# Convolution and mixture of experts on a graph: choice of experts, experts and output moved into the edge loop

### What does this kernel compute?

```python
x = x + conv(bfp_quantize(layernorm_channels(x)), bfp_quantize(w)) + bias
t = to_tokens(x)                                    # M = 50176 tokens of 64
xf = layernorm(t)
h = (xf @ W_gat).reshape(M, 4, 4)                   # 4 heads, 4 values
src, dst = edges + self loops
e = leaky_relu(a_src[src] + a_dst[dst], 0.2)
ee = exp(e - segment_max(e, dst))
alpha = ee / segment_sum(ee, dst)[dst]
agg = segment_sum(h[src] * alpha, dst) + b_gat
scores = (layernorm(agg) * gamma + beta).reshape(M, 4, 4).mean(1)
topk_s, topk_i = top_k(scores, 2)
w = softmax(topk_s)
for ei in range(4):
    g = where(topk_i == ei, w, 0).sum(-1)
    out += g * (gelu(xf @ W1[ei] + b1[ei]) @ W2[ei] + b2[ei])
return from_tokens(t + out)
```

### What does the change do?

Blocks of nodes stand in the edge list by ascending number of units, so that the j-th block to come is complete after a group known beforehand (`FULL_AFTER`). VectorE computes rank, start and order of the blocks when the edges are sorted. After that group, `choose` computes the gates of the block's 1,024 nodes, and four expert steps follow at fixed groups (`STEP_AT`): two `up` matmuls and two `down` matmuls of 512 tokens, eight matmuls of 128 columns that spread the gate over the channels, and on VectorE a multiply and an add into the residual. The output of a block is written in 16 pieces. In 135 of the 137 groups, one or two steps are due once the first block is complete; four are due behind the last group. The matmuls that turned the one-hot matrix are replaced: the targets' low bits are turned once, stored to DRAM, loaded to all partitions per group, and ScalarE forms `relu(1 - abs(...))`. `x1_d` and `t_d` change layout, the loops are unrolled in full, and the last stage is deleted.

```diff
+FULL_AFTER = [-(-((j + 1) * MAX_UNITS // NB) // UG) for j in range(NB)]
+STEP_AT = [FULL_AFTER[j] + e * (FULL_AFTER[j + 1] - FULL_AFTER[j]) // EXPERTS if j + 1 < NB else NG for j in range(NB) for e in range(EXPERTS)]
...
+                L(dve.scalar_tensor_tensor(out=end_b[:], in0=units_b[:], scalar=float(TWIN), in1=lane[:, 0:NB], op0=ALU.mult, op1=ALU.add))
+                L(dve.tensor_tensor(smaller, across(end_b[:], NB), down(end_b[:], NB), ALU.is_lt))
+                L(dve.tensor_reduce(rank_b[:], smaller, AX.X, ALU.add))
+                L(dve.tensor_tensor(smaller, smaller, across(units_b[:], NB), ALU.mult))
+                L(dve.tensor_reduce(start_b[:], smaller, AX.X, ALU.add))
...
+                def load_lo(g):
+                    if g >= LO_BUFS:
+                        sp.wait_ge(s["lo_gap_ready"], g - LO_BUFS + 1)
+                    sp.dma_start(lo_rows[:, g % LO_BUFS, :],
+                                 lo_d[g * G:(g + 1) * G, :].rearrange("(k t) l -> k (t l)", k=1).broadcast_to([P, G * P])).then_inc(lo_loaded[g % LO_BUFS], 16)
...
+                    sp.wait_ge(s["weighted"], (j + 1) * EXPERTS)
+                    for p in range(PIECES):
+                        h, at = p // (PIECES // 2), p % (PIECES // 2) * PIECE
+                        sp.dma_start(out_pieces[bass.ds(places[p], 1), bass.ds(rows[p], 1)].rearrange("b k c n -> (b k c) n"),
+                                     X1[h * CH:(h + 1) * CH, j % X_BUFS, at:at + PIECE]).then_inc(x_out[j % X_BUFS], 16)
...
+                def lane_match(g):
...
+                    act.activation(lo_gap[:], lo_rows[:, g % LO_BUFS, :], ACT.Abs, bias=lane_no[:], scale=-1.0).then_inc(s["lo_gap_ready"], 1)
...
+                    act.activation(lo_hot_t[:].rearrange("p t e -> p (t e)"), lo_gap[:], ACT.Relu, bias=ones[:, 0:1], scale=-1.0).then_inc(s["lo_hot_t_ready"], 1)
...
-                        mm = pe.transpose(A[:, j // 4, (j % 4) * P:(j % 4 + 1) * P], lo_hot[:, k, half * G // 2 + j, :], ident[:])
...
+                def up(j, e):
...
+                    for h in range(2):
+                        a = slice(h * CH, (h + 1) * CH)
+                        mm = pe.matmul(A[:, h, :], w1s[a, e, :], T[a, j % 2, :], start=True, stop=True)
...
+                def down(j, e):
...
+                    for h in range(2):
+                        mm = pe.matmul(A[h * CH:(h + 1) * CH, 2, :], w2s[:, e, :], hid[:, h, :], start=True, stop=True)
+                    mm.then_inc(s["expert_done"], 1)
+                    if e == 0:
+                        pe.wait_ge(s["gate_ready"], j + 1)
+                    if v:
+                        pe.wait_ge(s["weighted"], v)
+                    for q in range(HI // 2):
+                        for h in range(2):
+                            mm = pe.matmul(A[h * CH:(h + 1) * CH, 3, q * P:(q + 1) * P], gate[:, j % 2, h * (HI // 2) + q, e:e + 1].broadcast_to([P, CH]),
+                                           ident[:], start=True, stop=True)
+                    mm.then_inc(s["gate_spread"], 1)
...
+                for g in range(NG):
+                    due = steps_due(g)
+                    scatter(g, range(0, PAIRS // 2))
+                    for step in due[0:1]:
+                        up(*step)
+                    scatter(g, range(PAIRS // 2, PAIRS))
+                    if g + 2 < NG:
+                        pick_dst(g + 2, 0)
+                    for step in due[0:1]:
+                        down(*step)
+                    for step in due[1:2]:
+                        up(*step)
+                    if g + 2 < NG:
+                        pick_dst(g + 2, 1)
+                    for step in due[1:2]:
+                        down(*step)
...
+                def choose(j):
+
+                    here = acc[:, bass.ds(block_at(dve, j), HI), :]
...
+                    for _ in range(3):
+                        L(dve.tensor_tensor(fit, inv, inv, ALU.mult))
+                        L(dve.scalar_tensor_tensor(out=fit, in0=fit, scalar=-0.5, in1=var, op0=ALU.mult, op1=ALU.mult))
+                        L(dve.scalar_tensor_tensor(out=inv, in0=fit, scalar=1.5, in1=inv, op0=ALU.add, op1=ALU.mult))
...
+                    dve.tensor_tensor(gate[:, j % 2], rank[:], wide(one[:, :, 1:2], EXPERTS), ALU.mult).then_inc(s["gate_ready"], 1)
+
+                def weigh_expert(j, e):
...
+                    L(dve.tensor_tensor(A[:, 3, :], plain[:, v % 2], A[:, 3, :], ALU.mult))
+                    dve.tensor_tensor(mixed, mixed, A[:, 3, :], ALU.add).then_inc(s["weighted"], 1)
...
+                for g in range(NG):
+                    late_steps = steps_due(g - 1)[1:2] if g else []
+                    if g + 2 < NG:
+                        one_hots(g + 2)
+                    for j, e in late_steps:
+                        weigh_expert(j, e)
+                    if g + 1 < NG:
+                        pick_damp(g + 1)
                     add_up(g)
...
+                    if g + 1 < NG:
+                        weigh(g + 1)
+                        spread_out(g + 1)
+                    for j, e in steps_due(g)[0:1]:
+                        weigh_expert(j, e)
+                    for j in gates_due(g):
+                        choose(j)
+                for j, e in steps_due(NG - 1)[1:2] + steps_due(NG):
+                    weigh_expert(j, e)
```

More of the change, by code:

```diff
@@ L101 @@
 EXPERTS, HID = 4, 128
[L102 to L109, removed]
+HALF_BLK = BLK // 2
+PIECE = 64
+ROOT_BITS = 0x5F3759DF
+PIECES = BLK // PIECE
+IMAGE_PIECES = HGT * WID // PIECE
+IMAGE_MUL, IMAGE_SHIFT = 1338, 16
+assert IMAGE_PIECES * PIECE == HGT * WID and all(p * IMAGE_MUL >> IMAGE_SHIFT == p // IMAGE_PIECES for p in range(NB * PIECES))
+LO_CHUNKS = -(-TILES // P)
+LO_BANKS = -(-LO_CHUNKS // 8)
+assert TILES % P and LO_BANKS <= 4
+FULL_AFTER = [-(-((j + 1) * MAX_UNITS // NB) // UG) for j in range(NB)]
+STEP_AT = [FULL_AFTER[j] + e * (FULL_AFTER[j + 1] - FULL_AFTER[j]) // EXPERTS if j + 1 < NB else NG for j in range(NB) for e in range(EXPERTS)]
+LAST_STEP = STEP_AT[EXPERTS - 1::EXPERTS]
+assert FULL_AFTER[NB - 1] == NG and max(STEP_AT.count(g) for g in range(NG)) <= 2
 class Signal:
@@ new lines, in _ @@
+                L(dve.tensor_tensor(smaller, across(rank_b[:], NB), down(lane[:, 0:NB], NB), ALU.is_equal))
+                L(dve.tensor_tensor(smaller, smaller, across(lane[:, 0:NB], NB), ALU.mult))
+                L(dve.tensor_reduce(order_b[:], smaller, AX.X, ALU.add))
+                L(dve.tensor_scalar(order_i[:], order_b[:], float(HI), None, ALU.mult))
+                pieces = piece_i[:].rearrange("p (b v n) -> p b v n", v=2, n=PIECES)
+                image, place_in = pieces[:, :, 0, :], pieces[:, :, 1, :]
@@ L1055, in unit_blocks, with block_at, gates_due, steps_due @@
                     skip_runtime_bounds_check_because="the blocks are clamped to the last one where they are made")[1]
[L1057 to L1061, removed]
+            def block_at(eng, j):
+                return nc.values_load_multi_w_load_instructions(
+                    order_i[0:1, bass.ds(j, 1)], engines=[eng.engine], min_val=0, max_val=NQ - HI,
+                    skip_runtime_bounds_check_because="the order of the blocks is a permutation of them")[1][0]
+            def gates_due(g):
+                return [j for j in range(NB) if FULL_AFTER[j] == g + 1]
+            def steps_due(g):
+                return [(j, e) for j in range(NB) for e in range(EXPERTS) if STEP_AT[j * EXPERTS + e] == g]
             raw = lo_hot[:].rearrange("p b t l -> p (b t l)").bitcast(F16)[:, 0:PLACES * RUN * FIELDS]
@@ new lines, in load_block @@
+                def load_block(j):
+                    q = block_at(sp, j)
+                    if j >= 2:
+                        sp.wait_ge(s["hidden"], (j - 1) * EXPERTS)
+                    for h in range(2):
+                        sp.dma_start(T[h * CH:(h + 1) * CH, j % 2].rearrange("c (q l) -> c q l", l=P),
+                                     t_d.rearrange("c (q l) -> c q l", l=P)[:, bass.ds(q + h * (HI // 2), HI // 2), :]).then_inc(t_loaded[j % 2], 16)
+                    if j >= X_BUFS:
+                        sp.wait_ge(x_out[j % X_BUFS], j // X_BUFS * PIECES * 16)
+                    for h in range(2):
+                        sp.dma_start(X1[h * CH:(h + 1) * CH, j % X_BUFS].rearrange("c (q l) -> c q l", l=P),
+                                     x1_d.rearrange("c (q l) -> c q l", l=P)[:, bass.ds(q + h * (HI // 2), HI // 2), :]).then_inc(x_loaded[j % X_BUFS], 16)
@@ new lines, in _, with store_block @@
+                out_pieces = out.rearrange("b c r w -> b c (r w)").rearrange("b c (k n) -> b k c n", n=PIECE)
+                def store_block(j):
+                    places = nc.values_load_multi_w_load_instructions(
+                        piece_i[0:1, j * 2 * PIECES:j * 2 * PIECES + PIECES], engines=[sp.engine], min_val=0, max_val=B - 1,
```

(142 more changed lines are left out.)

499 lines of the change are left out of this document (164 added, 335 removed).

### Where does the old version spend its time?

How to read it: one execution, slowest core, us unless ns; L and a number is a source line. 1 busy time by engine, 2 the same in 40 slices (tenths; PEclk the granted TensorE clock), 3 DMA queues, 4 the chain that set the end, 5 groups by cost and what they waited for, 6 DMA issues and landing times. The chain is left out here.

```text
span 4384.7 us, 60136 instructions
## 1 busy us (share of the span) xinstructions
PE 3496.4 (80%) x19024; PEld 2414.3 (55%) x19025; DVE 2789.1 (64%) x3513; ACT 1013.6 (23%) x1820; POOL 2963.9 (68%) x2936
## 2 busy tenths in 40 slices
PE   4786333488853999999999999999999999986064
PEld 1454323355543766676676667666666666666010
DVE  8788999888864455455455545554545454545977
ACT  0110000011111333333333333333333333320100
POOL 3000788887757777777777777777777777776088
PEclk8898555688875899889889988988988898887555
DMA  1243111399989222222222222222222222221299
GB/s 51 60 103 84 43 48 48 48 116 115 122 114 86 37 38 34 37 37 37 33 37 37 34 36 37 37 33 33 37 34 36 33 37 36 35 27 10 93 301 340
DMA packets 357672, 284.59 MB, mean 65 GB/s; under 512 B 253586, under 2 KB 329938, under 8 KB 357204
## 3 DMA queue, kind: packets, MB, share of 16 engines
q1 hardware_dynamic: 245620, 199.65, 22.1%
q0 software_dynamic: 87552, 29.20, 7.2%
q10 hardware_dynamic: 24416, 54.71, 6.0%
HBM read 161.06 MB, written 122.27 MB: 65 GB/s over the span
## 5 line engine op out<-in xcount | busy, mean ns | idle before, releaser
L1097 POOL DMA_INDIRECT gath<-tab_d,src_no x2116 | 1996.6, 944 | 644.9 <-issue 644.9
L470 POOL DMA_INDIRECT edge_d<-run_slots,slots x544 | 672.9, 1237 | 569.4 <-ACT run_slots L669 406.6
L1401 DVE TENSOR_TENSOR acc<-acc,C 128x160 f32 x1090 | 349.8, 321 | 1043.8 <-PE C L1228 930.9
L1228 PEld LDWEIGHTS C<-spread,lo_hot 128*128 128x128 f32 x4360 | 776.9, 236 | 257.9 <-issue 194.7
L1228 PE MATMUL C<-spread,lo_hot 128*128 128x160 f32 x4360 | 846.4, 360 | 72.9 <-DVE spread L1389 71.0
L1212 PEld LDWEIGHTS C<-damp,lo_hot_t 128*128 128x128 f32 x4384 | 558.6, 207 | 85.6 <-issue 85.6
L1212 PE MATMUL C<-damp,lo_hot_t 128*128 x4384 | 575.5, 288 | 5.8 <-ACT lo_hot_t L1125 5.8
L1139 ACT ACTIVATE mlp<-A,b2s 64x392 f32<-64x392 f32 x512 | 298.0, 582 | 1068.8 <-PE A L1247 1068.8
L1237 PE MATMUL A<-T,w1s 64*128 64x392 f32 x1024 | 525.7, 596 | 23.4 <-DMA T<-t_d 23.4
L582 PE MATMUL C<-wide_rec,hot_lo 128*128 128x136 f16 x2048 | 271.7, 305 | 298.0 <-DVE wide_rec L844 298.0
L1247 PE MATMUL A<-hid,w2s 128*64 128x392 f32 x1024 | 451.8, 523 | 0.0
(11 more groups left out here) (272 smaller groups left out, 3247.0 us busy)
## 6 DMA issues: line engine op xcount, KB each, us to landing
mlp_d<-mlp ACTq DMA_DIRECT2D x128, 392.0 KB
mlp<-mlp_d SPq DMA_DIRECT2D x64, 784.0 KB, 6.5
gath<-tab_d,src_no POOLq DMA_INDIRECT x2116
pixels<-in_x SPq DMA_DIRECT2D x32, 392.0 KB, 6.4
src<-in_x SPq DMA_DIRECT2D x32, 392.0 KB, 6.5
T<-t_d SPq DMA_DIRECT2D x128, 98.0 KB
X<-x_d SPq DMA_DIRECT2D x64, 196.0 KB, 8.4
out<-X SPq DMA_DIRECT2D x128, 98.0 KB, 6.8
```

Source lines behind the costliest of these rows:

```text
L470: pool.indirect_dma_start(edge_d, bass.IndirectOffsetOnAxis(ap=slots[:, k, c:c + 1], axis=0), run_slots[:, k, c * RUN:(c + 1) * RUN, :].re ...
L1097: pool.indirect_dma_start(gath[:, g % BUFS, j, :], None, node_d if g < BUFS else tab_d, bass.IndirectOffsetOnAxis(ap=src_no[:, t:t + 1], a ...
L1228: mm = pe.matmul(C[:, bank, at:at + HI * VALS], lo_hot[:, k % UNROLL, u * U + j, :], spread[:, u * U + j].rearrange("p h v -> p (h v)"), s ...
L1401: L(dve.tensor_tensor(here, here, C[:, bank, at:at + HI * VALS].rearrange("p (h v) -> p h v", h=HI), ALU.add))
```

### How long did it take before?

| | |
|---|---|
| median of 3 runs | 4388.38 us (4383.29 to 4395.43) |
| profiled execution | 4386.45 us, span 4384.7 us |
| PE busy | 3496.4 us, 80% |
| DVE busy | 2789.1 us, 64% |
| POOL busy | 2963.9 us, 68% |
| ACT busy | 1013.6 us, 23% |
| HBM read, written | 161.06 MB, 122.27 MB |

### Faster or slower?

Change in run time: -3.6%.

The changed kernel took 4237.47 us (median), the kernel before 4391.91 us beside it: a ratio of 0.9641, 95% interval 0.9614 to 0.9668. It is 3.6% faster, where 4440 us and slower had been forecast.

The account below looks back on a forecast made before the run. GpSimd's gathers were taken to pace the loop at 20.0 us a group, with TensorE nearly full and `choose` adding stalls. 4388 - 247 (deleted stage) + 20 (ordering) + 280 (loop) = 4441 us, predicted as 4440, range 4260 to 4590 us.

Parts of the forecast that it names:

- the stage behind the loop: End of the kernel: deleting the stage of about 307 us, with some 60 us in its place, saves 247 us.
- What paces the loop before: Edge loop: 16 GpSimd gathers pace a group at 20.0 us, 2740 us for 137; TensorE has next to nothing to spare.
- its successor: End of the kernel: a last `choose`, four expert steps at low clock and final output pieces, some 60 us.
- Ordering of the blocks: First stage: ordering the blocks adds about 20 us.
- The price of an expert step on TensorE: Loop: two ups 2.4, two downs 2.3, eight gate matmuls 2.0 us; 1.43 steps add 9.6 us a group.
- the 9.3 us that were taken off: Loop, TensorE: two turns of 1.09 us and four up and down pairs of 1.79 us go, per group.
- The wait behind `choose`: Loop: `choose`, about 10 us on VectorE, delays `add_up`; TensorE stands some 6 to 9 us in each of 49 blocks.
- the 8 us of work that TensorE was to have beside it: Loop, during `choose`: TensorE has about 8 us of work, VectorE then about 17 us.
- The forecast of 200 to 350 us more for the loop: Loop: blocks of three groups take about 65 us against 60, of two about 50 against 40; 280 us taken.
- the low clock for the end of the kernel: Behind the loop: the four last expert steps run at a low clock, within the some 60 us there.
- The other side as it was written: Loop: four gather buffers absorb stalls, loop keeps 2740 us, whole takes 4161 us; chance of faster by over 0.3%: 0.36.
- the forecast change (+53): Whole kernel: slower, from 4388 to 4441 us; chance of slower by over 0.3%: 0.57.

### Why was the prediction wrong?

The main cause of the measured gain is that the stage behind the loop is gone, 274 us from the last `spread_out` to the end (327.3 to 53.6 us), while the loop, which took over its work, grew by 101 us only (2676.4 to 2777.6 us). It could take it over at so small a price because the expert and gate matmuls now come in pairs that use different halves of TensorE's array and run side by side: with the same matmuls forced one behind the other, the kernel took 4348.57 us in place of 4231.43, 1.0% faster than before in place of 3.6%.

- **What paces the loop before.** The prediction had the gathers at 20.0 us a group with TensorE close behind. Right: with a quarter of the gathers left out of the kernel before, the loop fell only to 19.04 us a group, with TensorE busy for 1576 of 1600 us.
- **The stage behind the loop.** Put at 247 us saved, measured at 274 us. Right in kind, 27 us too small: its successor, priced at 60 us, took about 33 (53.6 us less the 21 us from the last `spread_out` to the point at which the old stage began).
- **Ordering of the blocks.** Put at 20 us, and about right. The order itself takes 16 us on VectorE (102.0 to 117.9 us of the trace). The first `spread_out` comes 30 us later in the profiled run of the changed kernel, but only 20 to 23 us later than the 1381.0 us of before in four other runs with the same first stage (1401.3 to 1403.6 us). What the other 9 us of that run are, no run isolated.
- **The price of an expert step on TensorE: the step that failed.** The prediction said "scaled by columns from 392 to 512, two ups take 2.4 us, two downs 2.3, and eight gate matmuls, priced from the scatter's 2.44 us for eight, 2.0", 6.7 us a step and 9.6 us a group, and so a little more than the 9.3 us that were taken off. Measured: 1.13 us for two ups and 1.88 us for two downs with the eight gate matmuls, 3.0 us a step, 4.3 us a group. The two ups read partitions 0 to 63 and 64 to 127 and fill 64 rows of the array each (64*128 in the rows of the profile), the downs and the gates write partitions 0 to 63 and 64 to 127 and fill 64 columns each (128*64); one 392-column up alone took 0.92 us before, two of 512 columns now take 1.13, and the second starts 0.01 us after the first. Forced apart, the two ups took 2.30 us and the whole step 5.3 us; the gates, put in another order without any wait, took 1.87 us in place of 1.04. The Trainium skill ("TensorE: Matmul & The Clock Gate", "Part 3: Packing small matmuls — row/col tiling") says that matmuls at different tile positions run concurrently in the same array; the trace agrees, with 1.13 against 2.30 us. The row to distrust was the single half-array matmul of before: its time is right for one, but not twice that for two.
- **The wait behind `choose`.** Right in mechanism: `choose` takes 10.1 us, as forecast, and TensorE stands still behind it, for 13.6 us in one group of the trace (2507.73 to 2521.33 us) where 6 to 9 were forecast: of the 8 us of work that TensorE was to have beside it, 3.9 us were there (2503.81 to 2507.73), as the `up` among it is short too. But as TensorE's other work had shrunk by some 5 us a group, it made up most of the wait in the groups between. The forecast of 200 to 350 us more for the loop came to 101; with the halves apart it came to 218 in the profiled run.
- **Where the 101 us come from.** From the wait behind `choose` and the low clock behind the waits together. Filling TensorE's waits with idle matmuls, `choose` whole, raised the granted clock from 0.80 to 0.93 and brought the loop to 2709.4 us and the kernel to 4170.92 us; cutting `choose` to 3 instructions, the clock at 0.83, brought 2695.7 us and 4151.3 us. Either one takes away most of it, and how the 101 us divide between the two is not shown. The prediction had counted the low clock for the end of the kernel, but not for the matmuls that follow each wait.
- **The other side as it was written.** "The four gather buffers absorb the stalls, the loop keeps the gathers' 2740 us, and the whole takes 4161 us" got the side, but not quite the mechanism: with a quarter of the gathers left out the changed kernel still took 4233.21 us, so that its loop is no longer paced by gathers but by VectorE and TensorE, 2% above their pace. The buffers did keep the gathers going (2766 us from first to last, against 2732 before), but the last `spread_out` came 70.9 us behind the last gather in place of 10.7. With TensorE's waits filled, the kernel did come to the 4170.92 us just named.

The sum, with what was measured in the trace: 4384.7 + 29.6 + 101.2 - 273.7 = 4241.8 us. Of the 196 us between the forecast change (+53) and the measured one (-143), 179 are the loop (280 against 101). Forcing the halves apart gives back 117 of these 179 in the loop, in a profiled run that was 20 us above the median of its five; that the remainder is the rest of the mispriced step (6.7 against 5.3 us even apart) is argued, not shown.

### What carries over to other kernels?

Before scaling a matmul's time from a row of the profile, look at the part of the array it uses and at what stands next to it: two matmuls on different halves cost little more than one here (1.13 us against the 2.30 us of both apart), and work added in such pairs may lower TensorE's load although the column count rises. When a chain on one engine must sit in front of another engine's work, count the stall twice: its own length, which buffers and slack may absorb, and the stretch at half clock behind it, which comes on top where nothing else sets the pace (here 30 ns on each of 32 scatter instructions a group). A stage that is deleted is worth its length less what takes its place (here 327 us against 54), so price first what the loop that inherits its work has to spare, in the engine that will wait and not in the one that waits now.

### What did the runs show of the hardware?

- Four instructions of two 512-column matmuls on 64 rows each took 1.13 us side by side and 2.30 us one behind the other, with a wait between them; sixteen instructions of eight 128-column matmuls of 64 columns of the array took 1.04 us with the halves alternating and 1.87 us with one half after the other, with no wait. Switching between such halves and full-array matmuls left no gap that the timeline shows: the pick that follows the gates started at 2502.44 us, while the gates were modelled to end at 2502.51. By the starts of single instructions the switch cost at most some 0.1 us: the pick starts 0.20 us behind the last gate instruction, where gate instructions of one half start 0.11 us apart.
- The clock after a wait, from the timeline of the changed kernel. Behind an idle stretch of 3.07 us, with no `choose` in it, the 16 scatter instructions took 4.63 us, behind one of 1.47 us they took 2.44 us. The granted clock was 1.00 before the longer stretch, 0.89 in it and 0.50 behind it:

```profile
2539.03 2.44 PE L1333 MATMUL C<-spread,lo_hot 128*128 128x160 f32 x16 [1.47 <-DVEq L1509]
...
2553.34 4.63 PE L1333 MATMUL C<-spread,lo_hot 128*128 128x160 f32 x16 [3.07 <-DVEq L1509]
```

```profile
2545.00:2550.00 5.00, 5.00 (x38) 4.27 (x36) 4.90 (x5) 3.81 (x2) 3.78 (x5) 1.00 0.42 119
2550.00:2553.30 3.30, 0.27 (x2) 0.00 (x0) 2.27 (x5) 1.11 (x1) 2.67 (x3) 0.89 0.15 12
2553.40:2558.00 4.60, 4.60 (x18) 4.60 (x19) 1.28 (x4) 0.00 (x0) 3.50 (x4) 0.50 0.09 11
```

- More TensorE work made the kernel faster: 2569 idle matmul instructions in 1600 us, 295.2 us of busy time, and 61 us less in all.
